# Rope attention: the order of scores, weighting and output-weight rounding around the odd units

## The diff under test

For `rope`, the scores of an odd unit are issued on TensorE in the unit in front, before that unit's weighting of V; on VectorE its scaling, maxima and subtraction stand before the lower halves of the outputs of the unit in front; and ScalarE rounds the four chunks of output weights of a group before it rounds the outputs of the group's first unit. Even units and the second attention keep their order.

```diff
 @block.tensor
             for u in range(UNITS - 2):
-                scores(u)
+                if not (rope and u % 2):
+                    scores(u)
                 work = filling(*divmod(u, 4))
...
                 if keys_after(u):
                     turn_keys(*keys_after(u))
+                if rope and u % 2 == 0:
+                    scores(u + 1)
                 weigh(u)
 @block.vector
                 work = filling(*divmod(u, 4))
-                scale_scores(u)
+                if not (rope and u % 2):
+                    scale_scores(u)
...
                 take_q(u + 2, 0)
                 take_q(u + 2, 1)
+                if rope and u % 2 == 0:
+                    scale_scores(u + 1)
                 out_low(u)
 @block.scalar
                 if keys_after(u):
                     copy_keys(*keys_after(u))
+                if n == 0 and rope:
+                    round_w(g, *range(C_O, C_O + GROUP))
                 round_out(u)
                 if n == 1:
                     round_w(g + 1, C_Q, C_Q + 1)
-                if n == 0:
+                if n == 0 and not rope:
                     round_w(g, *range(C_O, C_O + GROUP))
```

## The program it belongs to

```python
q = (query @ wq).reshape(bs, sq, 32, 128).transpose((0, 2, 1, 3))
k = (key @ wk).reshape(bs, sk, 8, 1, 128)
v = (value @ wv).reshape(bs, sk, 8, 1, 128)
...
q, k = _apply_rope(q, 0), _apply_rope(k, 0)
raw = jnp.einsum('bhqd,bhkd->bhqk', q, k) / scale
attn = jax.nn.softmax(raw + mask, axis=-1)
out = jnp.einsum('bhqk,bhkd->bhqd', attn, v)
return out.transpose((0, 2, 1, 3)).reshape(bs, sq, 4096) @ wo
```

## Baseline

| | before |
|---|---|
| time, median of 3 (us) | 1543.27 (1542.86 to 1543.92) |
| profiled execution: time, span (us) | 1543.14, 1541.4 |
| PE busy, share of the span | 1483.0 us, 96% |
| PEld (weight load) busy | 1273.7 us, 83% |
| VectorE (DVE) busy | 950.2 us, 62% |
| ScalarE (ACT) busy | 595.9 us, 39% |
| GpSimd (POOL) busy | 564.4 us, 37% |
| mean granted TensorE clock | 0.988 of full speed |

### Profiler output for the unedited kernel

One profiled execution on the slowest core, in us unless ns is written; L12 is line 12 of the kernel. 1 busy time (PEld: TensorE's weight loads), 2 busy tenths in 40 slices (PEclk: granted clock), 3 DMA queues, 4 the chain that ended last, 5 costly groups with the idle time before them and its releaser, 6 DMA issues.

```text
span 1541.4 us, 28681 instructions
## 1 busy us (share of the span) xinstructions
PE 1483.0 (96%) x11533; PEld 1273.7 (83%) x11536; DVE 950.2 (62%) x1983; ACT 595.9 (39%) x1434; POOL 564.4 (37%) x468
## 2 busy tenths in 40 slices
PE   6899999999999998999899999999999999999985
PEld 5788888888888876887788899888889988888973
DVE  7666566666656675666866556455655645565588
ACT  4222132222213234442355353444435344444556
POOL 4544363534435333652134122222312222231258
PEclk9899999999999999999899999999999999999999
DMA  6011120101101003220112011110101101020201
GB/s 196 28 42 42 28 62 22 56 28 42 42 28 55 15 21 96 68 70 21 41 29 70 1 42 28 28 42 15 56 1 42 28 29 42 9 60 3 80 5 55
DMA packets 84302, 64.45 MB, mean 42 GB/s; under 512 B 7280, under 2 KB 71024, under 8 KB 84176
## 3 DMA queue, kind: packets, MB, share of 16 engines
q1 hardware_dynamic: 83600, 62.47, 14.0%
q10 hardware_dynamic: 576, 0.20, 0.1%
HBM read 60.56 MB, written 2.10 MB: 41 GB/s over the span
## 4 chain that ended last, share of the span: by engine, by line
PE 47%; DVE 2%; POOL 1%; issue 1%; ACT 0%; DVEq 0%; ACTq 0%; POOLq 0%
PE att_proj L70 35%; PE att_att L798 4%; PE att_sco L756 4%; PE att_att L773 2%; PE att_proj L720 1%; PE att_sco L735 1%; POOL ffn_y L476 0%; DVE ffn_top L428 0%; DVE ffn_y L470 0%; POOL x_rows L414 0%; DVE ffn_y L424 0%; PE att_att L242 0%; DVE stats L383 0%; DVE x_rows L1048 0%; ACT ffn_y L435 0%
## 5 line engine op out<-in xcount | busy, mean ns | idle before, releaser
L148 POOL TENSOR_TENSOR att_w_lo<-w_raw,att_w_hi 128x512 fp32r<-128x512 f32 x160 | 203.4, 1295 | 211.4 <-ACT att_w_hi L143 203.9
L1406 POOL TENSOR_TENSOR att_probs<-att_probs,att_total 128x512 f32<-128x512 f32 x64 | 82.8, 1294 | 457.2 <-DVE att_total L1032 344.8
L70 PE MATMUL att_proj<-att_w_hi,kv_hi 128*128 128x256 f32 x768 | 221.8, 289 | 10.3 <-DVE kv_lo L260 10.2
L70 PE MATMUL att_proj<-att_w_lo,kv_hi 128*128 128x256 f32 x768 | 217.0, 283 | 0.0
L70 PE MATMUL att_proj<-att_w_hi,kv_lo 128*128 128x256 f32 x768 | 216.8, 282 | 0.0
L70 PE MATMUL att_proj<-kv_hi,att_w_hi 128*128 128x512 f32 x512 | 209.6, 409 | 1.5 <-DVE kv_lo L251 1.5
L70 PE MATMUL att_proj<-att_w_hi,att_o_hi 128*128 128x512 f32 x512 | 206.2, 403 | 1.9 <-issue 1.9
L70 PE MATMUL att_proj<-kv_hi,att_w_lo 128*128 128x512 f32 x512 | 203.3, 397 | 0.0
L70 PE MATMUL att_proj<-kv_lo,att_w_hi 128*128 128x512 f32 x512 | 203.1, 397 | 0.0
L70 PE MATMUL att_proj<-att_w_lo,att_o_hi 128*128 128x512 f32 x512 | 201.0, 393 | 0.0
L1048 DVE TENSOR_TENSOR x_rows<-att_proj,x_rows 128x512 f32<-128x512 f32 x128 | 88.4, 690 | 182.6 <-PE att_proj L70 182.6
(11 more groups left out here) (167 smaller groups left out, 2739.2 us busy)
## 6 DMA issues: line engine op xcount, KB each, us to landing
w_raw<-in_wq SPq DMA_DIRECT2D x64, 256.0 KB, 2.9
w_raw<-in_wo SPq DMA_DIRECT2D x64, 256.0 KB, 2.8
w_raw<-in_wk SPq DMA_DIRECT2D x16, 256.0 KB, 3.1
w_raw<-in_wv SPq DMA_DIRECT2D x16, 256.0 KB, 3.2
w_raw<-in_gate_t SPq DMA_DIRECT2D x10, 256.0 KB, 2.9
w_raw<-in_up_t SPq DMA_DIRECT2D x10, 256.0 KB, 3.2
w_raw<-in_down_t SPq DMA_DIRECT2D x10, 256.0 KB, 3.0
spare<-in_ctx_t SPq DMA_DIRECT2D x4, 512.0 KB, 5.5
```

What stands on the lines that cost most here:

```text
L70: ins = eng.matmul(out, a, b, start=(first and n == 0), stop=(last and n == 3 * len(terms) - 1))
L148: eng.tensor_tensor(self.lo[:, chunk], self.raw[:, n % RAW_SLOTS], raw(self.hi[:, chunk]), ALU.subtract)\
L1406: eng.tensor_tensor(probs[:, u % 2, 0:n], probs[:, u % 2, 0:n], total[:, u % 2, 0:n].unsqueeze(2).broadcast_to([P, n, KL]), ALU.mult)\
```

## Timing with the edit

New time over old: 0.9958, so close to no change.

| | after | before, same comparison |
|---|---|---|
| time, median (us) | 1536.20 (1535.02 to 1538.10, 5 runs) | 1542.86 (1540.50 to 1543.92, 5 runs) |
| ratio to before | 0.9958, 95% interval 0.9947 to 0.9970 | |
| profiled execution: time, span (us) | 1538.10, 1536.3 | 1543.14, 1541.4 |
| PE busy | 1481.3 us, 96% | 1483.0 us, 96% |

The change saves 6.7 us by the medians.

The account below looks back on a forecast made before the run. TensorE was taken to bound the rope attention, its main waits being for GpSimd's normalisation; 3.1 us (seven waits) plus 2.1 us (unit 1) gave 5.2 us, from 1543.3 to 1538.1 us; predicted 1538.0 us, range 1535.3 to 1541.0.

Parts of the forecast that it names:

- The seven small waits: First odd unit of each later group: TensorE's waits for GpSimd's normalisation, some 0.45 us each, all 3.1 us taken away.
- Either covers 0.45 us: Those odd units: GpSimd gaining about 2.5 us, or VectorE's softmax starting about 1.3 us sooner, each suffices to remove the wait.
- Unit 1: Its 2.60 us wait at the transposes shrinks by an estimated 2.1 us; VectorE's part gives 1.3, GpSimd's 2.5.
- forecast of 5.2 us: Rope attention: total saving, 3.1 us from seven waits plus 2.1 us from unit 1, 1543.3 to 1538.1 us.
- What was feared: Four roundings delay the outputs' rounding; eight groups wait some 0.5 us longer: about 1547 us; slower by over 0.2%, chance 0.04.
- the change of shape: TensorE, scores issued ahead of the weighting: a possible cost the forecast called not shown, with no size given.

## Looking back

### Why the forecast held, and which terms were off

**The main cause.** In the first odd unit of each group, GpSimd's list held the normalisation of the probabilities behind splits of output weights (the subtractions that give their lower halves), and those had waited 2.5 us for ScalarE to round. TensorE waited at the transposes, some 0.45 us in each of seven such units. Rounding ahead of the outputs lets GpSimd through. With that rounding alone the time from unit 2's transposes to unit 31's is 473.46 us, as with the whole change (473.47), against 477.85 before, and the kernel took 1538.9 us against 1543.2. With two of a group's four splits alone moved behind the normalisation on GpSimd it is 473.46 us too, and the kernel took 1535.7 us. With the scores and maxima alone moved the seven waits grew from 0.45 to 1.36 us and the kernel took 1549.3 us.

**The seven small waits: right cause, size too small.** They were forecast to give 3.1 us, the sum of TensorE's idle time. They gave 477.85 - 473.47 = 4.4 us, 0.6 us each. The idle time that the profile shows on the matmul row (0.45 us) begins at the modelled end of the matmul in front; the weight loads of the same transposes had 0.87 us of idle time ahead of them. The time saved lay between the two.

**"Either covers 0.45 us": half wrong.** The forecast let VectorE's 1.3 us or GpSimd's 2.5 us each suffice. VectorE's could not, since the reciprocals were 1.7 us ahead of the normalisation already; and moving the scores ahead of the weighting puts the weighting, the outputs and a rounding behind them later. That half of the change alone costs 6 us; together with the sooner rounding it costs nothing that can be seen, and it is not needed either: GpSimd's two splits alone moved gave 1535.7 us, the whole change 1536.0.

**Unit 1: the wait was over-estimated, the clock left out.** Its wait was forecast to fall by 2.1 us, with 2.5 us on offer from GpSimd's queue and 1.3 from VectorE; it fell by 1.34 (2.60 to 1.26). The queue could not give 2.5, since the reciprocals were done only 0.97 us ahead of the normalisation (64.89 against 65.86): with GpSimd's splits alone moved the wait fell by 0.87, to 1.73. VectorE's part added the other 0.47 and not 1.3, mainly because the subtraction of the maxima now runs beside a split on GpSimd and took 1.70 us instead of 1.09. Yet from unit 0's transposes to unit 2's the profile shows 33.88 us instead of 37.76, 3.88 less. The other 2.54 us are matmuls that ran at lower clock before: 6.10 against 4.86 us from unit 0's transposes to the small matmuls that follow the queries, and 21.01 against 19.71 us from unit 1's transposes to unit 2's. In part of each of these stretches the clock was granted at 0.50 of full speed, the lower of TensorE's two levels (1.2 instead of 2.4 GHz). The busy time of the engines (PE, PEld, DVE, ACT, POOL) and, as the last three numbers of a line, granted clock, DMA share and GB/s in those stretches, before:

```profile
50.00:57.00 7.00, 6.79 (x28) 5.24 (x30) 0.58 (x1) 0.60 (x1) 2.08 (x3) 0.56 0.01 2
66.00:72.00 6.00, 5.04 (x20) 4.18 (x20) 1.14 (x3) 0.60 (x1) 2.81 (x3) 0.72 0.29 84
```

and after:

```profile
50.00:57.00 7.00, 6.47 (x56) 5.34 (x58) 1.47 (x3) 2.68 (x5) 4.93 (x5) 0.76 0.18 49
66.00:72.00 6.00, 6.00 (x68) 5.00 (x67) 3.76 (x6) 2.73 (x5) 1.57 (x2) 1.00 0.01 3
```

The first stretch lies behind unit 0's wait, 3.56 us in both; the clock came back sooner in the second trace. That cannot be put down to the change, since up to unit 0's transposes the change leaves every engine's list as it was: with the rounding alone moved the same stretch has 0.56, with GpSimd's splits alone 0.82. In the second stretch the clock fell behind the wait of 2.60 us and not behind the one of 1.26; but with the scores and maxima alone moved the wait is 3.49 us and the stretch behind it has 1.00. So the order accounts for 4.4 + 1.3 = 5.7 us of the measured 6.7 (7.2 when it was measured again); the rest, which the clock may have given, stays open, as the kernel before has one trace alone.

That the forecast of 5.2 us comes near these 5.7 is in part luck: 1.3 us too little for the seven waits and 0.8 too much for unit 1 nearly cancel, and the clock had no term.

**What was given back.** At the last transposes of the first attention the changed kernel is 7.94 us ahead (565.82 to 557.88), at the end of the span 5.0. The difference went outside what the change touches. The first stretch holds the ternary part's last matmuls, the second the end of the second attention, before:

```profile
700.00:730.00 30.00, 28.17 (x123) 21.61 (x122) 17.69 (x30) 8.21 (x15) 5.04 (x4) 1.00 0.07 21
1470.00:1482.00 12.00, 9.77 (x60) 8.27 (x58) 9.96 (x29) 7.79 (x26) 4.22 (x5) 1.00 0.00 0
```

and after:

```profile
700.00:730.00 30.00, 28.17 (x117) 22.32 (x116) 18.67 (x31) 6.10 (x11) 2.55 (x2) 0.94 0.00 1
1470.00:1482.00 12.00, 11.13 (x64) 9.51 (x65) 8.95 (x27) 5.46 (x11) 2.64 (x5) 0.86 0.01 1
```

The lower clock follows waits as long as before (1.83 us; 1.91 against 1.89). It cost 1.8 us from the first attention's last transposes to the second's first (237.81 against 236.03) and 1.6 us over the second's last two units (31.06 against 29.50). Both falls are also in the second profile of the changed kernel and in that with the rounding alone moved; they are in none of the three profiles without the sooner rounding (before, the scores and maxima alone, GpSimd's splits alone). Each of the three profiles with them is the longest of its kernel's executions, and the changed kernel ran up to 3.1 us faster than its first profile. Whether the new order makes the falls likelier or they are chance was not tried. The clock goes with differences of this size in the eleven runs with the rounding alone moved: the four longest (1539.04 to 1540.00 us) had a mean granted clock of 0.986, the five shortest (1533.97 to 1537.99 us) 0.990 to 0.992.

**What was feared and did not come.** The roundings ahead of the outputs hold nothing back: ScalarE is idle 2.26 us behind them. The forecast left open what scores ahead of the weighting cost TensorE at the change of shape: nothing that can be seen, since from unit 2's transposes to unit 31's it is 473.47 us with that order and, with the rounding alone moved, 473.46 without.

### What to carry to other kernels

An engine that works through its list in order delays what is urgent by whatever stands ahead of it, and by what that waits for: when a late step starts with no idle time on its own engine, look for the idle time further up the same list and free that. A step that is moved forward on one engine pushes others back on the next ones; test the parts of a reordering apart, since here one part alone cost 6 us, and two splits moved on GpSimd alone gave as much as the whole. And differences of 1 to 3 us between two profiles can be TensorE's clock behind equal waits (1.2 to 1.8 us a fall here): compare stretches of equal clock before naming a cause.

### What was unexpected of the hardware

VectorE's subtraction of the maxima, two operands in SBUF, took 0.69 us where no GpSimd operation was under way, 1.09 where a split of weights was in its last half microsecond, and 1.70 where a split had just begun (unit 1 of the changed kernel); the pair of splits it met there took 2.99 instead of 2.55 us. In these traces it took longer by nearly what was left of the GpSimd operation when it started: 0.40 us longer with 0.55 left, 0.82 with 0.97 left (unit 6 before), 1.01 with 1.15 left. The Trainium skill ("SBUF — State Buffer", Who interferes with whom) says that a VectorE instruction with two SBUF inputs contends with a GpSimd instruction that reads SBUF and that issue order decides who blocks. The traces agree: with the scores and maxima alone moved, the subtraction started first (126.24, 0.69 us) and the pair of splits behind it (126.51) was what took longer, 2.83 us, the first of the two 1.58 instead of 1.30.

Whether the granted clock falls behind a wait did not go by the wait's length alone: in unit 1 it fell behind 2.60 us and not behind 2.37 or 3.49 us, and behind the 1.83 us in the ternary part it fell in three of six profiles. The Trainium skill ("TensorE: Matmul & The Clock Gate", What's actually happening) says that one and the same kernel shows different numbers of slow matmuls from run to run. No run here shows that of one kernel: the two profiles of the changed kernel both have 0.76 of full clock from 50 to 57 us. Between kernels whose lists are the same up to unit 0's transposes it differs, with 0.56, 0.76 and 0.82 in that stretch behind a wait of about 3.56 us.
